# Statistics and normalisation of a core's own tokens in a two-block kernel (state-space block and quantised feed-forward)

### What does this kernel compute?

```python
def _layernorm(x, axis=-1, eps=1e-5):
    m = jnp.mean(x, axis=axis, keepdims=True)
    v = jnp.var(x, axis=axis, keepdims=True)
    return (x - m) / jnp.sqrt(v + eps)
...
# attn(h), h = _layernorm(x)
    mu = x.mean(-1, keepdims=True)
    var = ((x - mu) ** 2).mean(-1, keepdims=True)
    xn = (x - mu) / jnp.sqrt(var + 1e-05) * ln_g + ln_b
    xz = xn @ W_in.T + b_in
    x_proj, z = jnp.split(xz, 2, axis=-1)
    z = jax.nn.silu(z)
    B_proj = x_proj @ W_B.T * dt.mean()
    ...  # x_mean: decaying sum of B_proj over all earlier tokens
    y = x_mean @ W_C.T + D_skip * x_proj
    y = y * z
    return y @ W_out.T + b_out + residual
...
x = x + _layernorm(attn(_layernorm(x)))
x = x + _layernorm(ffn(_layernorm(x)))
```

### What does the change do?

The own tokens are read once, from `xo_t`, in forward order and by units of 410. Units 0 and 4 use a slot of `f_xt` (as does unit 3), units 1 and 2 the buffer of the past runs, and the same data serve for sums and normalisation. Unit 0's sums are taken with the ones column before the folded weight is there; its projections follow in another bank (`sb_mgz`). `t_stat` turns the two rows of sums of one unit to columns, GpSimd works out CA and CB with pow (`g_stat`, each operation behind a wait for the one before), and `t_ab` spreads them. VectorE multiplies and adds on blocks of four channel blocks without g and b; ScalarE applies g and b in place, and makes the high part of four blocks at once. ScalarE and VectorE do this behind the evictions of the groups. Own projections are turned in one go (`t_own`, `t_turn`), all columns are worked out at group 16, and the past runs sit at groups 5 to 14. Loads of past tokens wait for a unit that holds their buffer. Small constants are loaded behind the weights and own tokens.

```diff
-RUNS = [(47 + 4 * i, min(51 + 4 * i, NC)) for i in range(5)] + [(4 * i, min(4 * i + 4, 47)) for i in range(12)]
-NOWN = 5
 TC = 410
 NTC = 5
+NOWN = NTC
+RUNS = [None] * NOWN + [(4 * i, 4 * i + 4) for i in range(12)]
...
+RUN_AT = (5, 6, 7, 8, 9, 9, 10, 11, 12, 13, 13, 14)
+SQ_AT = (4, 5, 6, 7, 8, 9, 9, 10, 11, 12, 13, 13)
...
+    def run_x(v):
+
+        if v < NOWN:
+            h, o, w = ((sb_xt, 0, 2 * KD * TC), (sb_xr, 0, 2 * KD * 512), (sb_xr, KD * 512, 2 * KD * 512),
+                       (sb_xt, KD * TC, 2 * KD * TC), (sb_xt, 0, 2 * KD * TC))[v]
+            return h, o, w, TC
+        return sb_xr, ((v + 1) % 2) * KD * 512, 2 * KD * 512, 512
+
...
+        for ic in range(KD):
+            e.dma_start(out=sb_nat.ap()[:, ic * D:(ic + 1) * D], in_=d_wnat[:, ic * D:(ic + 1) * D]
+                        ).then_inc(*NATLD[ic].dma())
+        s_xt(e, 1)
+        for j in range(2):
+            s_wr(e, j)
+        for n in range(2, 4):
+            s_xt(e, n)
...
+        e.wait_ge(*XN_V.at("lo", 0, 1))
+        s_xt(e, 4)
...
-        for v in range(NOWN):
+        t_run(e, 0)
+        t_ab(e, 0)
+        for v in range(1, 3):
             t_run(e, v)
-            if v:
-                t_chunks(e, v - 1)
-        t_chunks(e, NOWN - 1)
-        e.wait_ge(*CO_V.at("own"))
-        for n in range(2):
-            t_ab(e, n)
...
+            t_stat(e, v)
+        t_ab(e, 1)
...
+            if i in (0, 3, 6):
+                t_ab(e, 2 + i // 3)
+            if i in (0, 2):
+                t_run(e, 3 + i // 2)
+            if i in (1, 3):
+                t_stat(e, 3 + i // 2)
+            if i == 4:
+                t_own(e)
+            if i == 5:
+                t_turn(e)
+                t_c12(e)
+            for v in those(RUN_AT, i):
+                t_run(e, v)
+            for v in those(RUN_AT, i - 1):
+                t_chunks(e, v)
...
+    def t_stat(e, n):
+        e.wait_ge(*(RN_V.at("rawt", n) if n else RN_V.at("sums")))
+        if n:
+            e.wait_ge(*(SC_V.at(n - 1) if n > 1 else SU_V.at("m")))
+        for i, c, j, m in PIECES:
+            e.matmul(ps[5][:, 8 * n + 2 * i:8 * n + 2 * i + 2], rawt_of(n)[:, c - j:c - j + 128], sb_sel.ap()[:, 16:18],
+                     start=True, stop=True).then_inc(*SC_T.up(n))
+
+    def t_own(e):
+
+        e.wait_ge(*RN_V.at("rawt", NOWN - 1))
+        e.wait_ge(*SC_V.at(NOWN - 1))
+        for j in range(NT):
+            e.matmul(ps[5][:, j * RV:j * RV + RV], sb_rowt.ap()[:, 1 + j * 128:129 + j * 128], sb_sel.ap(),
+                     start=True, stop=True).then_inc(*CH_T.up("own"))
+
...
+        v_rawt(e, 0)
+        for hh in range(2):
+            v_norm(e, 0, hh)
+        v_rawt(e, 1)
+        v_stat(e, 1)
+        for hh in range(2):
+            v_normlo(e, 0, hh)
+        v_rawt(e, 2)
+        v_stat(e, 2)
+        v_wlo(e, 0)
+        v_wlo(e, 1)
+        for hh in range(2):
+            v_norm(e, 1, hh)
+        for hh in range(2):
+            v_normlo(e, 1, hh)
+        v_wlo(e, 2)
+        for i, (mi, n) in enumerate(GROUPS):
+            if i == 0:
+                v_rawt(e, 3)
+            if i in (0, 3, 6):
+                for hh in range(2):
+                    v_norm(e, 2 + i // 3, hh)
+                if i == 0:
+                    v_stat(e, 3)
+                for hh in range(2):
+                    v_normlo(e, 2 + i // 3, hh)
+            if i == 2:
+                v_rawt(e, 4)
+            if i == 3:
+                v_stat(e, 4)
...
-    def v_norm(e, n):
-        e.wait_ge(*XTLD[n % 2].at(n))
+    def v_norm(e, n, hh):
+        x = x_half(n, hh)
         e.wait_ge(*AB_A.at(n))
-        for k in range(KD + 1):
-            if k < KD:
-                x = xt_of(n, k)
-                e.scalar_tensor_tensor(x, x, vc("gc", k), ab_of(n, 0), op0=ALU.mult, op1=ALU.mult).then_inc(*XN_V.up())
-                e.wait_ge(*XN_V.last())
-                e.scalar_tensor_tensor(x, ab_of(n, 1), vc("gc", k), x, op0=ALU.mult, op1=ALU.add
-                                       ).then_inc(*XN_V.up("x", n, k))
-            if k:
-                e.wait_ge(*XN_A.at(n, k - 1))
-                e.scalar_tensor_tensor(xs(1, k - 1, n * TC, TC), xt_of(n, k - 1), vc("bc", k - 1), xs(0, k - 1, n * TC, TC),
-                                       op0=ALU.add, op1=ALU.subtract).then_inc(*XN_V.up("lo", n, k - 1))
+        e.tensor_tensor(x, x, ab_rep(n, 0), op=ALU.mult).then_inc(*XN_V.up())
+        e.wait_ge(*XN_V.last())
+        e.tensor_tensor(x, x, ab_rep(n, 1), op=ALU.add).then_inc(*XN_V.up("x", n, hh))
+
+    def v_normlo(e, n, hh):
+        e.wait_ge(*XN_A.at(n, hh))
+        e.tensor_tensor(xs_half(1, n, hh), x_half(n, hh), xs_half(0, n, hh), op=ALU.subtract).then_inc(*XN_V.up("lo", n, hh))
...
-        for v in range(1, NOWN):
-            a_sq(e, v)
-        a_cols(e, 47, NC, "own")
-        for n in range(2):
-            a_ab(e, n)
-        a_xhi(e, 0)
+        a_sq(e, 1)
+        a_whi(e, 0)
+        a_ab(e, 0)
+        a_xn(e, 0, 0)
+        a_sq(e, 2)
+        a_xn(e, 0, 1)
+        a_whi(e, 1)
+        a_ab(e, 1)
+        a_xn(e, 1, 0)
         a_whi(e, 2)
-        a_xhi(e, 1)
+        a_xn(e, 1, 1)
+        a_sq(e, 3)
         for i, (mi, n) in enumerate(GROUPS):
-            if mi == 0 and n + 2 < NTC:
-                a_ab(e, n + 2)
-                a_xhi(e, n + 2)
             e.wait_ge(*WI_T.at(i))
             if i > 2:
                 e.wait_ge(*XZ[i % 3].at(i - 3))
...
             for j in range(3, NZ):
                 if LAST[j - 3] == i:
                     a_whi(e, j)
-            if i in AT_SQ:
-                a_sq(e, AT_SQ[i])
+            if i in (0, 3, 6):
+                a_ab(e, 2 + i // 3)
+                a_xn(e, 2 + i // 3, 0)
+            if i in (1, 4, 7):
+                a_xn(e, 2 + i // 3, 1)
+            if i == 1:
+                a_sq(e, 4)
+            for v in those(SQ_AT, i):
+                a_sq(e, v)
...
-    def a_xhi(e, n):
-        for k in range(KD):
-            e.wait_ge(*XN_V.at("x", n, k))
-            e.activation(xs(0, k, n * TC, TC), xt_of(n, k), AF.Identity, bias=vc("bc", k)
-                         ).then_inc(*XN_A.up(n, k))
+    def a_xn(e, n, hh):
+        e.wait_ge(*XN_V.at("x", n, hh))
+        for k in range(4 * hh, 4 * hh + 4):
+            e.activation(x_of(n, k), x_of(n, k), AF.Identity, bias=vc("bc", k), scale=vc("gc", k)).then_inc(*XN_A.up())
+        e.wait_ge(*XN_A.last())
+        e.activation(xs_half(0, n, hh), x_half(n, hh), AF.Copy).then_inc(*XN_A.up(n, hh))
...
+        s_xt(e, 0)
+        for n in range(4):
+            g_stat(e, n)
+        for v in range(NOWN, NRUN):
             c0, c1 = RUNS[v]
-            n = (c1 - c0) * 128
-            if v > 1:
+            if v < NOWN + 2:
+                e.wait_ge(*XN_V.at("lo", v - NOWN + 1, 1))
+            else:
                 e.wait_ge(*RN_T.at("sq", v - 2, 1))
-            e.dma_start(out=caps(sb_xr, (v % 2) * KD * 512, [[2 * KD * 512, 128], [512, KD], [1, n]]),
-                        in_=capd(d_xr, c0 * 128, [[KD * NC * 128, 128], [NC * 128, KD], [1, n]])).then_inc(*XRLD[v % 2].dma(v))
+            if v == NOWN + 1:
+                g_stat(e, 4)
+            e.dma_start(out=caps(sb_xr, ((v + 1) % 2) * KD * 512, [[2 * KD * 512, 128], [512, KD], [1, 512]]),
+                        in_=capd(d_xr, c0 * 128, [[KD * NC * 128, 128], [NC * 128, KD], [1, 512]])
+                        ).then_inc(*XRLD[(v + 1) % 2].dma(v))
...
+    def g_stat(e, n):
...
+        e.tensor_scalar(nm, stat(0), -1.0, None, op0=ALU.mult).then_inc(*SC_G.up())
+        e.tensor_tensor(var, nm, nm, op=ALU.mult).then_inc(*SC_G.up())
+        e.tensor_tensor(var, stat(1), var, op=ALU.subtract).then_inc(*SC_G.up())
+        e.tensor_scalar(r1, var, EPS, None, op0=ALU.add).then_inc(*SC_G.up())
+        e.tensor_tensor(r1, r1, root, op=ALU.pow).then_inc(*SC_G.up())
+        e.tensor_tensor(t, var, r1, op=ALU.mult).then_inc(*SC_G.up())
+        e.tensor_tensor(t, t, r1, op=ALU.mult).then_inc(*SC_G.up())
+        e.tensor_scalar(t, t, EPS, None, op0=ALU.add).then_inc(*SC_G.up())
+        e.tensor_tensor(t, t, root, op=ALU.pow).then_inc(*SC_G.up())
+        e.tensor_tensor(ca, r1, t, op=ALU.mult).then_inc(*SC_G.up())
+        e.tensor_tensor(cb, nm, ca, op=ALU.mult).then_inc(*SC_G.up(n))
```

More of the change, by code:

```diff
@@ L50, with those @@
 XROW = 2 * XR
-AT_SQ = {2 + p: NOWN + p for p in range(12)}
-AT_RUN = {3 + p: NOWN + p for p in range(12)}
-AT_CHUNKS = {4 + p: NOWN + p for p in range(12)}
+RUN_AT = (5, 6, 7, 8, 9, 9, 10, 11, 12, 13, 13, 14)
+SQ_AT = (4, 5, 6, 7, 8, 9, 9, 10, 11, 12, 13, 13)
+def those(places, i):
+    return [NOWN + p for p, at in enumerate(places) if at == i]
+AT_SHIFT = 20
 AT_COLS = 16
@@ L712, in tensor @@
     def tensor(e):
-        e.wait_ge(*CONST.end())
+        e.wait_ge(*VECLD.end())
         e.wait_ge(*SU_V.at("dt"))
         e.matmul(ps[7][:, 0:8], ones_bc, dt[:, 0:8], start=True, stop=True).then_inc(*SU_T.up("dtsum"))
+        t_sums(e)
```

(92 more changed lines are left out.)

189 lines of the change are left out of this document (96 added, 93 removed).

### What does the profiler show before the change?

How to read it: one execution, slowest core, us unless ns; L and a number is a source line. 1 busy time by engine, 2 the same in 40 slices (tenths; PEclk the granted TensorE clock), 3 DMA queues, 4 the chain that set the end, 5 groups by cost and what they waited for, 6 DMA issues and landing times.

```text
span 1500.3 us, 22572 instructions; the slowest of 8 cores (1487.7 to 1500.3 us)
## 1 busy us (share of the span) xinstructions
PE 1268.0 (85%) x6774; PEld 647.0 (43%) x6774; DVE 873.7 (58%) x1459; ACT 816.0 (54%) x1157; POOL 275.9 (18%) x609
## 2 busy tenths in 40 slices
PE   1685889978999799999989698757878989989977
PEld 0273344557545355554434343323333334445533
DVE  0157441443103454435667677659988988888872
ACT  1334444467796244333556555449966655665651
POOL 0000000000000122211222221148821111111101
PEclk9756889987999899999999898969989999999998
DMA  9734658678624687664633333355521011011011
GB/s 273 227 127 103 183 198 269 183 225 247 190 95 124 171 250 213 195 190 129 215 132 130 115 121 115 119 178 171 168 80 61 1 50 57 29 43 57 29 43 70
DMA packets 85892, 209.11 MB, mean 139 GB/s; under 512 B 16743, under 2 KB 45719, under 8 KB 83644
## 3 DMA queue, kind: packets, MB, share of 16 engines
q0 software_dynamic: 29680, 117.98, 25.0%
q1 hardware_dynamic: 56092, 89.69, 20.4%
HBM read 174.38 MB, written 33.26 MB: 138 GB/s over the span
## 4 chain that ended last, share of the span: by engine, by line
PE 46%; DVE 21%; DMA 11%; issue 11%; ACT 7%; SPq 3%; DVEq 1%; POOL 1%; ACTq 0%; POOLq 0%
PE psum L904 11%; PE psum L885 8%; PE psum L1061 8%; PE psum L1030 6%; PE psum L761 4%; DVE b_acc L1470 3%; DMA f_wr<-w_in_t 2%; DVE b_h L1521 2%; DMA f_xr<-x_rev_t 2%; DVE b_ha L1462 2%; DVE b_ha L1459 2%; PE psum L932 2%; DVE b_hx L1459 2%; PE psum L960 2%; DMA f_lab<-s_logat 1%
## 5 line engine op out<-in xcount | busy, mean ns | idle before, releaser
L1030 PE MATMUL psum<-b_xq,b_w1q 128*128 128x512 f16 (+2 forms) x1024 | 208.7, 348 | 46.3 <-DVE b_ev L1454 44.5
L1030 PEld LDWEIGHTS psum<-b_xq,b_w1q 128*128 128x128 fp8e4 x1024 | 95.3, 99 | 162.5 <-issue 97.4
L1061 PE MATMUL psum<-b_w2q,b_hqx 128*128 128x512 fp8e4 x512 | 129.1, 390 | 16.5 <-ACT b_w2q L1824 9.0
L1454 DVE TENSOR_TENSOR b_ev<-psum,b_rbc 128x512 f32<-128x512 f32 (+3 forms) x160 | 93.2, 585 | 63.8 <-PE psum L1030 32.3
L1061 PE MATMUL psum<-b_w2q,b_hq 128*128 128x512 fp8e4 x512 | 123.6, 383 | 0.0
L1470 DVE TENSOR_TENSOR b_acc<-b_acc,psum 128x384 f32<-128x384 f32 (+2 forms) x155 | 88.7, 572 | 12.2 <-ACT psum L1802 12.0
L1714 ACT ACTIVATE f_sq<-f_xr 128x2048 f32<-128x2048 f32 (+2 forms) x34 | 60.6, 1827 | 42.3 <-DMA f_xr<-x_rev_t 34.6
L1061 PEld LDWEIGHTS psum<-b_w2q,b_hqx 128*128 128x128 f16 x512 | 50.3, 99 | 77.1 <-issue 25.6
L761 PE MATMUL psum<-f_xh 128*128 128x410 bf16 x320 | 71.7, 373 | 12.9 <-ACT f_o L1584 12.9
L1788 ACT ACTIVATE b_ha<-b_ev,c_cw 128x384 f32<-128x384 f32 (+2 forms) x80 | 50.5, 634 | 51.2 <-DVE b_ev L1454 25.9
L1061 PEld LDWEIGHTS psum<-b_w2q,b_hq 128*128 128x128 f16 x512 | 50.4, 99 | 56.7 <-issue 3.3
(11 more groups left out here) (235 smaller groups left out, 2457.5 us busy)
## 6 DMA issues: line engine op xcount, KB each, us to landing
f_xr<-x_rev_t POOLq DMA_DIRECT2D x15, 2048.0 KB, 11.3
f_pk<-w_t POOLq DMA_DIRECT2D x16, 1024.0 KB, 7.8
b_wca<-w_t POOLq DMA_DIRECT2D x32, 512.0 KB, 5.1
b_wcb<-w_t POOLq DMA_DIRECT2D x32, 512.0 KB, 5.1
b_wck<-w_t POOLq DMA_DIRECT2D x32, 512.0 KB, 3.9
f_xt<-xo_t SPq DMA_DIRECT2D x5, 1640.0 KB, 11.5
s_sz<-f_o SPq DMA_DIRECT2D x40, 205.0 KB, 5.3
b_gz<-s_sz SPq DMA_DIRECT2D x40, 205.0 KB, 4.5
```

The source lines that it names most:

```text
L1030: e.matmul(win(p, g), w1s_of(k, g) if p == 0 else w1_of(k, g), sb_xq.ap()[:, k * WX:k * WX + width(p)], start=k == 0, stop=k == KD - 1).th ...
L1061: e.matmul(ps[4 + (t % 2) * 2 + half], hq_of(t, kh), sb_w2q.ap()[:, kh * D + half * 512:kh * D + half * 512 + 512], start=kh == 0, stop=kh ...
L1454: e.tensor_tensor(ev(p, g, COLS[p] + 2 - n, n), win(p, g), sb_rbc.ap()[:, 0:n], op=ALU.mult).then_inc(*F_V.up("ev", p, g))
```

### What were the times without the change?

| | before |
|---|---|
| median of three runs | 1507.76 us (1503.16 to 1509.48) |
| the profiled execution, its own time | 1501.82 us |
| span of the slowest core in it | 1500.3 us |
| PE (TensorE matmul) busy | 1268.0 us (85%) |
| DVE (VectorE) busy | 873.7 us (58%) |
| ACT (ScalarE) busy | 816.0 us (54%) |
| POOL (GpSimd) busy | 275.9 us (18%) |
| moved by DMA | 209.11 MB |
| chain that ended last | PE 46%, DVE 21%, DMA 11%, issue 11%, ACT 7% |

### What was expected?

TensorE's work from group 0 to 15, about 150 us plus 10 us, was taken as the bound, with column roots at about 230 us instead of 285; 55 us less, minus 5 us for new waits, gave 1,458 us (1,438 to 1,480).

### Faster or slower?

The edit cost 0.84% of the run time.

The change makes the kernel slower: 1518.72 us as a median of 20 runs, against 1503.03 us for the kernel before in as many. Some runs fall in a slow state of the chip, in which the cores of one die show a lower clock and the time is some per cent longer; every ratio here compares the other runs alone, and it is 1.0084 (95% interval 1.0063 to 1.0104), or 12.6 us more. Single cores' roots lie up to 8 us and their ends up to 16 us off such a mean, so the ends are judged by the ratio of timed runs, and where the time went by the trace.

A forecast was written before the change was run, and what follows sets the result against it.

The forecast's parts named there:

- the front: Start of the kernel: first group at 64 us instead of 112, own tokens read once, each unit normalised by itself.
- VectorE's work: Normalisation: six wide operations of 1.9 us on 1,640 columns, 11.5 us per unit instead of 15.4.
- the sum of TensorE's work: Group 0 to 15: groups at 4.2 us, twelve past runs at 5.4 us, own runs, broadcasts; about 150 us, the bound.
- plus 10 us for a lower clock and late loads: Allowance on top of TensorE's work of about 150 us from group 0 to group 15.
- New waits between in-order queues: 5 us taken off the summed gain of 55 us for such waits.
- strongest way to end slower: Units wait on ScalarE and VectorE in turn at low TensorE clock, past loads stack up; 1,520 us; slower 0.02.
- past loads that stack up: Part of the slower outcome: past loads, now waiting for buffers of own units, stack up behind.
- The reading of the kernel before: From 112 to 212 us VectorE's normalisation paces it: 15.4 us per unit, in a chain with ScalarE.
- The 4 us saved per unit in the loop: Wide VectorE operations save 4 us on each of the units normalised in the loop.
- 5 us that mostly hides: Small GpSimd work for unit 0, ahead of the first group: 5 us, mostly hidden.
- The loads: Loads at 11 us for 2 MB give nearly the same bound as TensorE's work from group 0 to 15.

The follow-up runs named there:

- thin loads: Past-token loads from the third past run on cut to one of eight channel blocks (wrong data); ratio to before 1.0022 in the changed kernel, 0.9945 in the kernel before.

### Why was the prediction wrong?

**Outcome and main cause.** Forecast were 1,458 us and a gain of 50 us; the kernel became 12.6 us slower, 1.0084 of before. Main cause: after the change TensorE waits for short copies that stand in VectorE's in-order list behind a low part of the normalisation, and part of the work behind such a wait runs at the lower clock. The wait for the copy of unit 4's sums was 11.1 us and the longest one for a copy of a past run's columns 5.9 us on core 0. With three such copies moved ahead of the low parts, and everything else of the change kept, the kernel took 1.0001 of before (0.9968 to 1.0034), and the column roots came at 278.0 us instead of 293.5. The roots don't tell the whole of it: with unit 4's copy alone moved they were level with before (282.6 and 282.2 us), and the kernel still took 1.0058 (1.0026 to 1.0090).

**Nearly right: the front.** The first group was put at 64 us; its first matmul runs at 70.9 us instead of 110.1. Group 4 is evicted at 126.0 us instead of 168.3.

**Right: VectorE's work.** Six wide operations of 1.9 us were forecast; they take 1.87 us, 11.2 us per unit.

**Right: the sum of TensorE's work.** "About 150 us" from group 0 to group 15 is 146.7 us at full speed by the trace.

**The step that failed: "plus 10 us for a lower clock and late loads".** The forecast took TensorE's work of 150 us as the bound of the stretch and allowed 10 us on top. From the first matmul of group 0 to the eviction of group 15 the changed kernel takes 215.9 us = 146.7 work + 30.0 clock + 39.1 idle, so 69 us where 10 were allowed. The kernel before takes 165.7 = 126.7 + 9.5 + 29.4 for the same groups. The sum treated work of one engine as a bound that the kernel would reach, in a stage where three engines pass each unit to and fro by fixed lists. New waits between in-order queues had 5 us in the forecast; the two that were found cost 14 us between groups 4 and 15 (160.7 us, and 146.5 with the three copies moved). The forecast had named this outcome as its strongest way to end slower, units waiting on ScalarE and VectorE in turn at a low TensorE clock, at 1,520 us; the median was 1518.72. It gave slower a chance of 0.02. The other half of that way, past loads that stack up, isn't what happened (below).

**The reading of the kernel before was half wrong too.** Its normalisation from 112 to 212 us was called the pace of that time. But ten of the twelve past runs and the groups filled TensorE from group 4 on: 94% busy (101.1 of 107.5 us), at a clock of 0.96. The 4 us saved per unit in the loop had little to give there. What the change could win was the serial front, 42 us, and it moved 17 us of TensorE's work behind it. TensorE's account up to group 15 shows the exchange: idle time falls by 5 us only (78.4 to 73.2), clock rises by 11 (26.4 to 37.5), work by 5 (171.0 to 176.0).

**The small GpSimd work, "5 us that mostly hides".** Its eleven operations took 5.4 us from start to end for unit 4, when VectorE stood idle, and 14.6 us for unit 2, beside wide VectorE operations. That delayed the spreading of unit 2's factors to 83.6 us. But with the same GpSimd work the version with the three copies moved was level with before, so it isn't the cause of the slowdown.

**The loads** were given as nearly as strong a bound as TensorE. Cut to an eighth from the third past run on, they took 0.6% from the changed kernel and as much from the kernel before, so they don't explain the difference.

**The clock.** Part of a wait's price comes behind it. The granted clock on core 0 was at the lower of its two levels, 1.2 of 2.4 GHz, from 125 to 145 us, when TensorE had gone idle at 121, and the group behind the wait took 6.85 us instead of 4.17. The Trainium skill, "TensorE: Matmul & The Clock Gate", section "What's actually happening", says that "the default state is throttled, and activity releases the throttle"; the trace agrees, with 2.90 us for eight matmuls behind the wait and 1.55 us once the clock is up. How much of the loss this is stays open. With the two waits filled by 72 useless matmuls, every wait kept, TensorE's time lost to clock between groups 4 and 15 fell from 18.6 to 16.1 us and the roots came 1 us earlier on cores 0, 1, 4 and 5, for one execution each.

**A second clock loss, on pairs of cores.** Cores 6 and 7 of the changed kernel were granted 0.81 of full speed for 112 us between 77 and 237 us, and lost 30 us to clock between groups 4 and 15 where the others lost 16 to 20. It is in the ratio too: of the 16 timed runs of the changed kernel that the ratio rests on, 12 had a pair of cores with a mean clock under 0.918, and took 1518.6 us in the mean; the 4 others took 1509.4. With the three copies moved 3 of 9 such runs had one, and of the 13 runs of the kernel before beside them none. So 1.0084 holds some of this, and the return to 1.0001 may, too; what sets it off no run tells, and moving the copies wasn't tested with it held fixed. On the four cores without it the copies alone take the stretch from 158.8 to 143.5 us.

**Open.** With all three copies moved the front is 44 us ahead of before at group 4, and the kernel only level. Between groups 4 and 15 the account has 19 us more work, 11 us more clock and 6 us more idle time than before on cores 0, 1, 4 and 5 (143.5 us against 107.3), which leaves the roots 7 us ahead (274.6 and 281.7 us). Those 7 us are lost behind the roots, as are the 0.6% of the version with one copy moved and the 0.8% by which the two kernels differ with thin loads, at level roots; 2 us of it are found (below), the rest isn't. Whether moving the past runs a group earlier helps on top is undecided: with unit 4's copy alone moved and the past runs earlier it was 1.0016 (0.9969 to 1.0064), roots at 286.2 us.

### What carries over to other kernels?

A lead at the front of a stage is worth only what the engine that bounds the rest of it can use: look at its idle time and its clock there before counting the lead, and count the work that moves behind it. When engines work in lists fixed beforehand, put a short copy that the bounding engine waits for ahead of every long operation which itself waits for a third engine; here moving three short copies took the kernel from 1.0084 to 1.0001 of before. An idle gap of the matrix engine can cost more than its length, since the work behind it runs at the lower clock: here a group behind an 11 us gap took 6.85 us instead of 4.17. When stages are compared by the trace, look at the granted clock core by core first: two cores at 0.81 in one execution made a mean that another execution couldn't be held against.

### What did the runs show of the hardware?

Two cores can be granted 0.81 of full speed together while the others have all of it. In the profiled executions of the changed kernel and the five made from it, four of six show it in the first stage, for 111 to 133 us in all, from 74 or 77 us until 235 or 238 us: cores 6 and 7 twice, cores 2 and 3 twice. It also comes later, as on cores 2 and 3 of the changed kernel from 506 to 667 us. The executions of the kernel before and of the one made from it show none.

Small GpSimd operations get slow beside wide VectorE ones. The same four operations of `g_stat` for unit 2 and, behind the dots, for unit 4, timeline of GpSimd, core 0, changed kernel:

```profile
73.23 1.47 POOL L2114 TENSOR_TENSOR f_stt<-f_stt 128x4 f32<-128x4 f32 x1
74.83 1.83 POOL L2116 TENSOR_TENSOR f_stt<-f_stt 128x4 f32<-128x4 f32 x1
76.83 1.64 POOL L2118 TENSOR_SCALAR f_stt<-f_stt 128x4 f32<-128x4 f32 x1 [0.16 <-POOL f_stt L2116]
78.62 2.63 POOL L2120 TENSOR_TENSOR f_stt<-f_stt,c_cst 128x4 f32<-128x4 f32 x1
...
135.25 0.20 POOL L2114 TENSOR_TENSOR f_stt<-f_stt 128x4 f32<-128x4 f32 x1
135.59 0.20 POOL L2116 TENSOR_TENSOR f_stt<-f_stt 128x4 f32<-128x4 f32 x1
135.95 0.23 POOL L2118 TENSOR_SCALAR f_stt<-f_stt 128x4 f32<-128x4 f32 x1 [0.16 <-POOL f_stt L2116]
136.32 1.04 POOL L2120 TENSOR_TENSOR f_stt<-f_stt,c_cst 128x4 f32<-128x4 f32 x1
```

From 73 to 80 us VectorE ran four operations of 1.87 us with two SBUF inputs each, and 0.20 us became up to 1.83; from 135 to 138 us it was idle. The Trainium skill, "SBUF — State Buffer", section "SBUF: two separate sides", describes the port pair that the two share as "an exclusive lock, not a bandwidth split". The trace agrees: the extra time of an operation, 1.3 to 1.6 us here, stays under one wide operation's 1.87 us.

Unchanged code far behind the change also moved a little: the second pass of the feed-forward, from VectorE's first operation of it to that of the third, takes 133.9 us (mean of six cores) instead of 131.7. It takes 133.3 to 133.7 us in the five kernels that were made from the changed one and 131.9 in the one made from the kernel before. No run tells why.
